# A fused attention, MLP and mixture-of-experts layer: routing weights by broadcast DMA and GpSimd instead of a selection matmul

## The chip, the cores and the metric

The kernel runs on one core of one Trainium2 chip. The metric is device microseconds of the whole program. TensorE multiplies matrices into PSUM, VectorE (DVE) and ScalarE (ACT) read and write PSUM and SBUF, GpSimd (POOL) reads and writes SBUF alone, and SyncE (SP) issues the DMAs. Each engine runs its own instructions in order and waits on semaphores for the others.

## The reference

The input is 8 sequences of 1024 tokens of 128 features. Each layer step computes, with a modulation by `c` ahead of either half:

```python
h = _layernorm(x) * (1 + ca) + sa
x = x + ga * attn_block(h)      # layernorm, q/k/v, elu+1, causal linear attention, out proj, layernorm, MLP 128-512-128
h = _layernorm(x) * (1 + cb) + sb
scores = sigmoid(h @ gate_w.T); s = scores + gate_bias
keep   = the 2 best of 4 groups of experts; idx = the 4 best experts within them
comb   = scores at idx, 0 elsewhere                       # [tokens, 16]
h1, h3 = einsum('td,eid->tei', h, w1), einsum('td,eid->tei', h, w3)
y = einsum('tei,edi,te->td', silu(h1) * h3, w2, comb)
z = silu(h @ ws1.T) * (h @ ws3.T) @ ws2.T                 # a shared expert
x = x + gb * (y + z)
```

All 16 experts are computed for every token, and `comb` weighs each expert's hidden values (64 per expert) before the down projection.

## The kernel before

The 8 sequences are taken in 8 steps. A step works on 4 tiles of 128 tokens of two sequences at once (`q` is 0 or 1, `W` = 512 columns each). Four steps are in flight in one call of `iteration(c, s, p, m)`: `m` gets its first layernorm, `p` its q/k/v, `s` its attention, MLP and routing, `c` its experts. The first iteration has no `c`, then come five full ones, one without `m`, one without `p` and `m`, and one with `c` alone. Every engine has the same skeleton, a loop over slots `n` = 0 to 19, into which the work of the other steps is laid by hand (`if s is not None and n == 11: ...`). That written order is the order of execution on each engine.

The experts go in 18 slots: for each `q`, 8 units of two experts (128 hidden rows) and a shared unit (`uu == UNITS`, slots 8 and 17). TensorE has float32r products of three matmuls each (`product`: high by high, low by high, high by low), so each operand exists as a high and a low part. For a regular unit `n`:

- `c_up`: first projection into `psA`, third into `psB` (the shared unit: one product into `psC`)
- `c_silu` on ScalarE: `g` = silu of `psA`
- `c_gu` on VectorE: `gu` = `psB` * `g` (L1062)
- `c_comb` on TensorE (L465): a matmul with the 0/1 matrix `sel` spreads the routing weights `combT` of the unit's two experts over the 128 rows, into `psC`
- `c_hidden` on VectorE: `hid` = `psC` * `gu` (L1071)
- `c_hi` on ScalarE (L669): the high part, `c_lo` on GpSimd (L807): the low part
- `c_down` on TensorE, two slots behind: product with `w2` into `psY`

In slot 6 (`MLP_SLOT`) TensorE runs the MLP of `s`: 8 products `a_f1` with a GELU each on ScalarE, 8 matmuls `a_f2`. The MoE input of `s` is made in slots 7 to 12: `a_X`, statistics `a_stats3`, `inv_std("X")` on GpSimd (its L768 is a power), `a_norm3` (L886), transposes `a_transpose3` (L319), `a_h2`, and the gate. The route, `a_route`, is a chain of 13 small links on VectorE in slots 13 to 17 (`score` L1011, `biased` L1013, `ge` L1022, `penalty` L1028, `comb` L1045). It ends in `parts`, eight transposes (`a_parts`) and the copy `a_combT`. Beside these VectorE has the attention's `a_mask` and `a_x1` (slots 0 to 3) and `p_elu` (L921, slot 11); GpSimd has `m_scale` and `m_shift` (L779, L783, slots 10 to 13), `a_h2lo` (L802, slots 16 and 1) and others. The first unit of the next step (`c_up(s, 0, None)`) is already run in slot 18. SP issues the loads of `x`, the copy of `X` to `Xo`, and the stores.

## Time and profile before

| | us |
|---|---|
| median of 3 runs | 753.9 (753.37 to 754.55) |
| the profiled execution | 752.92 |
| its span, first to last instruction | 751.0 |
| TensorE busy | 647.4 (86%) |
| VectorE busy | 528.6 (70%) |
| ScalarE busy | 396.1 (53%) |
| GpSimd busy | 380.0 (51%) |

Busy time of TensorE is modelled: matmuls are pipelined, and a row's duration overlaps the next row's. The clock column (PEclk) is the TensorE clock that was granted as a share of full speed. A row of a timeline names start, duration, engine, line and tiles, and in brackets how long the engine stood before it and what ended that.

### The profile page before, as it was taken

The numbers are of one execution on the slowest core, as the hardware profiler recorded it, in microseconds if no ns is written. First come the engines' busy times: TensorE is split into PE (matmuls) and PEld (weight loads), VectorE is DVE, ScalarE is ACT, GpSimd is POOL, SyncE is SP. The second block draws the span as 40 slices with busy tenths as digits, with TensorE's granted clock in tenths as the row PEclk, the third lists the DMA queues.
The fourth block names the chain that finished last, engine by engine and source line by source line (L and its number), as shares of the span: only waits on it lengthen the run. The fifth ranks groups of instructions, "written<-read, shape, count | busy, mean of one in ns | idle before, by whom it ended". The sixth has DMA issues, their size and how long they took to land.

```text
span 751.0 us, 9327 instructions
## 1 busy us (share of the span) xinstructions
PE 647.4 (86%) x2952; PEld 457.7 (61%) x2952; DVE 528.6 (70%) x1533; ACT 396.1 (53%) x697; POOL 380.0 (51%) x373
## 2 busy tenths in 40 slices
PE   4667669897999889897999889897999999799996
PEld 3444356566665666665665666666666766566674
DVE  7996366649883898649883898649882897368552
ACT  2514634674547735674547735674546642564443
POOL 2715243556553764456554754456554543445453
PEclk9556958999999999999999999999999999899998
DMA  8200010000120003000020003000010002000100
GB/s 244 57 1 0 29 56 1 0 1 14 40 61 1 0 14 99 1 1 14 31 69 0 2 14 100 0 0 16 22 50 0 1 15 71 0 2 14 43 14 15
DMA packets 29649, 20.92 MB, mean 28 GB/s; under 512 B 2144, under 2 KB 27680, under 8 KB 29600
## 3 DMA queue, kind: packets, MB, share of 16 engines
q1 hardware_dynamic: 29600, 20.33, 8.7%
q8 instruction: 24, 0.39, 0.2%
q14 instruction: 25, 0.20, 0.1%
HBM read 11.93 MB, written 4.19 MB: 21 GB/s over the span
## 4 chain that ended last, share of the span: by engine, by line
PE 52%; DVE 23%; ACT 12%; POOL 7%; issue 4%; DMA 1%; POOLq 0%; SPq 0%; DVEq 0%; ACTq 0%
PE psR L407 7%; DVE un L886 6%; PE psA L290 4%; PE psA L292 3%; PE psA L291 3%; ACT u L584 3%; PE psB L290 3%; POOL hid_l L807 3%; PE psB L291 3%; PE psB L292 3%; PE psY L290 3%; DVE hid L1071 3%; PE psR L380 3%; PE psC L465 2%; PE psR L319 2%
## 5 line engine op out<-in xcount | busy, mean ns | idle before, releaser
L807 POOL TENSOR_TENSOR hid_l<-hid,hid_h 128x512 fp32r<-128x512 f32 x144 | 186.3, 1294 | 265.7 <-ACT hid_h L669 265.1
L1062 DVE TENSOR_TENSOR gu<-psB,g 128x512 f32<-128x512 f32 x128 | 87.8, 686 | 133.7 <-ACT g L662 119.5
L662 ACT ACTIVATE g<-psA 128x512 f32<-128x512 f32 x128 | 75.7, 591 | 101.5 <-PE psA L292 100.9
L669 ACT ACTIVATE hid_h<-hid 128x512 fp32r<-128x512 f32 x144 | 90.2, 626 | 67.0 <-DVE hid L1071 60.3
L1071 DVE TENSOR_TENSOR hid<-psC,gu 128x512 f32<-128x512 f32 x128 | 87.8, 686 | 7.6 <-PE psC L465 5.2
L290 PE MATMUL psY<-hid_h,w_h 128*128 128x512 f32 x144 | 64.2, 446 | 8.9 <-POOL hid_l L807 8.4
L465 PE MATMUL psC<-combT,sel 128*128 128x512 f32 x128 | 58.1, 454 | 13.1 <-DVE hid L1071 10.7
L407 PE MATMUL psR<-gf,f 128*128 128x512 f32 x128 | 63.8, 592 | 0.0
L290 PE MATMUL psA<-h_h,w_h 128*128 128x512 f32 x128 | 62.5, 488 | 0.5
L291 PE MATMUL psY<-hid_h,w_l 128*128 128x512 f32 x144 | 58.0, 403 | 0.0
L292 PE MATMUL psY<-hid_l,w_h 128*128 128x512 f32 x144 | 57.7, 400 | 0.0
L290 PE MATMUL psB<-h_h,w_h 128*128 128x512 f32 x128 | 51.9, 406 | 2.2 <-DVE gu L1062 2.2
L292 PE MATMUL psA<-h_l,w_h 128*128 128x512 f32 x128 | 51.5, 402 | 0.0
L291 PE MATMUL psB<-h_h,w_l 128*128 128x512 f32 x128 | 51.2, 400 | 0.0
L291 PE MATMUL psA<-h_h,w_l 128*128 128x512 f32 x128 | 51.2, 400 | 0.0
L292 PE MATMUL psB<-h_l,w_h 128*128 128x512 f32 x128 | 51.1, 399 | 0.0
L319 PE MATMUL psR<-ident,un 128*128 128x128 f32 x128 | 20.4, 310 | 31.8 <-DVE un L886 31.8
L465 PEld LDWEIGHTS psC<-combT,sel 128*128 128x128 f32 x128 | 24.3, 190 | 36.5 <-DVE hid L1071 24.6
L584 ACT ACTIVATE u<-h,shift_h,rstd_h 128x128 f32<-128x128 f32 x64 | 26.1, 483 | 35.0 <-POOL shift_h L771 35.0
L319 PEld LDWEIGHTS psR<-ident,un 128*128 128x128 f32 x128 | 15.9, 157 | 41.3 <-DVE un L886 41.3
L290 PEld LDWEIGHTS psY<-hid_h,w_h 128*128 128x128 f32 x144 | 27.8, 193 | 20.2 <-issue 16.4
L290 PEld LDWEIGHTS psA<-h_h,w_h 128*128 128x128 f32 x128 | 24.7, 193 | 14.8 <-issue 4.9
(210 smaller groups left out, 1494.9 us busy)
## 6 DMA issues: line engine op xcount, KB each, us to landing
xa<-in_x SPq DMA_DIRECT2D x16, 256.0 KB, 3.4
xb<-in_x SPq DMA_DIRECT2D x16, 256.0 KB, 4.3
Xo<-X SPq DMA_DIRECT2D x8, 512.0 KB, 3.2
out<-o SPq DMA_DIRECT2D x16, 256.0 KB, 2.3
X<-in_w1T SPq DMA_DIRECT2D x1, 512.0 KB, 5.4
Xo<-in_w3T SPq DMA_DIRECT2D x1, 512.0 KB, 6.2
h2T<-in_w2T SPq DMA_DIRECT2D x1, 512.0 KB, 6.2
y<-in_sel SPq DMA_DIRECT2D x1, 512.0 KB, 5.8
```

The lines of the kernel that those rows point to most:

```text
L290: pe.matmul(out, w_h, x_h, start=start, stop=False)
L291: pe.matmul(out, w_l, x_h, start=False, stop=False)
L292: return pe.matmul(out, w_h, x_l, start=False, stop=stop)
L319: last = pe.transpose(bank[:, t * P:(t + 1) * P], src[:, t, :], ident[:, :])
L407: pe.matmul(psR[:, q, :], f2[:, j, :], gf[:, i % GF, :], start=(j == 0), stop=(j == FC - 1)).then_inc(f2_ps, 1)
L465: pe.matmul(psC[:, :], sel[:, uu, :], combT[:, q, :], start=True, stop=True).then_inc(comb_ps, 1)
L584: last = act.activation(dst[:, q, t, :], src[:, q, t, :], ACT.Identity, scale=rstd[name][:, k:k + 1], bias=shift[name][:, k:k + 1])
L662: act.activation(g[:, n % 2, :], psA[:, :], ACT.Silu).then_inc(silu_done, 1)
L669: act.activation(hid_h[rows, n % 3, :], hid[rows, n % 3, :], ACT.Copy).then_inc(hid_hi, 1)
L807: pool.tensor_tensor(hid_l[:, n % 3, :], hid[:, n % 3, :], hid_h[:, n % 3, :].bitcast(F32), ALU.subtract).then_inc(hid_lo, 1)
L1062: dve.tensor_tensor(gu[:, n % 2, :], psB[:, :], g[:, n % 2, :], ALU.mult).then_inc(gu_ready, 1)
L1071: dve.tensor_tensor(hid[:, n % 3, :], psC[:, :], gu[:, n % 2, :], ALU.mult).then_inc(hid_ready, 1)
```

## The change

- The routing weights are no longer spread by a matmul. The last link of the route writes `comb` in the order of the units, one transpose and one copy give `combT` (128 rows: unit, half, tile and expert of the pair), SP writes it to DRAM (`write_comb`), waits, and reads it back per unit, each half's row of 512 broadcast to 64 partitions, into a ring of four (`load_cb`, three units ahead).
- VectorE's `c_hidden` is one multiply, third projection by silu, into `hid`. GpSimd's new `c_weigh` multiplies `hid` by the weights into `hidc`. ScalarE takes the high part of `hidc`, VectorE the low part (`c_lo`).
- The third projection goes to `psB` and `psC` in turn, the shared unit's first product to `psA`.
- Down runs three slots behind (`LAG`), with four buffers of high and low parts.
- Several steps are laid into other slots: `aggregate("X")` and `inv_std("X")` one earlier, `a_norm3`, `a_transpose3`, `a_h2`, the gate and tanh one earlier, the route in slots 12 to 15 in 12 links, `m_norm` to 11 and 12, `m_scale` and `m_shift` to 12 to 15; in slot 7 silu comes ahead of `c_hi`.

```diff
+            def write_comb(s):
+                sp.wait_ge(combT_ready, s + 1)
+                sp.dma_start(a["comb_rows"][bass.ds(s, 1), :, :].rearrange("o p t -> (o p) t"), combT[:, :]).then_inc(comb_out, 16)
+                sp.wait_ge(comb_out, 16 * s + 16)
+            def load_cb(s, k):
+                unit = 2 * UNITS * s + k
+                if not isinstance(unit, int) or unit >= AHEAD:
+                    sp.wait_ge(hidc_ready, unit - AHEAD + 1)
+                cols = slice(k % UNITS * W, (k % UNITS + 1) * W)
+                for half in range(2):
+                    rows = slice(F * half, F * half + F)
+                    sp.dma_start(cb[rows, k % RING, :],
+                                 a["comb_units"][k // UNITS, half, bass.ds(s, 1), cols].rearrange("o t -> (o t)").partition_broadcast(F)).then_inc(cb_in[k % RING], 16)
...
                 if c is not None:
-                    for q in range(2):
-                        sp.wait_ge(out_ready, 2 * c + q + 1)
-                        sp.dma_start(rows_of(out_v, q, c), o[:, q, :, :]).then_inc(stored[q], 16)
+                    for k in range(AHEAD, 2 * UNITS):
+                        load_cb(c, k)
+                        if k == 2 * UNITS - 2:
+                            store_out(c, 0)
+                if s is not None:
+                    write_comb(s)
+                    for k in range(AHEAD):
+                        load_cb(s, k)
+                if c is not None:
+                    store_out(c, 1)
...
             def c_up(c, n, s):
-                if uu == UNITS:
-                    pe.wait_ge(hid_ready, 2 * ALLU * c + n)
-                    product(psC[:, :], w1_h[:, uu, :], w1_l[:, uu, :], h2_h[:, q, :], h2_l[:, q, :]).then_inc(w1_ps, 1)
-                    return
...
-                    pe.wait_ge(silu_done, 2 * ALLU * c + n - (uu == 0))
+                    pe.wait_ge(silu_done, 2 * ALLU * c + n)
+                    if uu == 0:
+                        pe.wait_ge(hid_ready, 2 * ALLU * c + n)
...
+                if uu == UNITS:
+                    return
+                if 2 * ALLU * c + n > 1:
+                    pe.wait_ge(hid_ready, 2 * ALLU * c + n - 1 - (uu < 2))
...
-            def c_comb(c, n):
-                pe.matmul(psC[:, :], sel[:, uu, :], combT[:, q, :], start=True, stop=True).then_inc(comb_ps, 1)
...
-            def c_lo(c, n):
-
-                pool.wait_ge(hid_hi, 2 * ALLU * c + n + 1)
-                pool.tensor_tensor(hid_l[:, n % 3, :], hid[:, n % 3, :], hid_h[:, n % 3, :].bitcast(F32),
-                                   ALU.subtract).then_inc(hid_lo, 1)
+            def c_weigh(c, n):
...
+                pool.wait_ge(cb_in[k % RING], 32 * (2 * UNITS // RING * c + k // RING + 1))
+                pool.wait_ge(hid_ready, 2 * ALLU * c + n + 1)
+                if 2 * ALLU * c + n > 2:
+                    pool.wait_ge(hid_lo, 2 * ALLU * c + n - 2)
+                pool.tensor_tensor(hidc[:, n % 3, :], hid[:, n % 2, :], cb[:, k % RING, :], ALU.mult).then_inc(hidc_ready, 1)
...
+                dve.wait_ge(w3_ps, 2 * UNITS * c + regular(n) + 1)
+                dve.tensor_tensor(hid[:, n % 2, :], bank_of(n)[:, :], g[:, n % 2, :], ALU.mult).then_inc(hid_ready, 1)
+            def c_lo(c, n):
+                dve.wait_ge(hid_hi, 2 * ALLU * c + n + 1)
+                rows = slice(0, P) if n % ALLU < UNITS else slice(F, P)
+                k = slot_of(c, n)
+                dve.tensor_tensor(hid_l[rows, k, :], hidc[rows, n % 3, :], hid_h[rows, k, :].bitcast(F32),
+                                  ALU.subtract).then_inc(hid_lo, 1)
...
-            route_slots = {13: (0, 3), 14: (3, 6), 15: (6, 9), 16: (9, 11), 17: (11, 13)}
+            route_slots = {12: (0, 3), 13: (3, 6), 14: (6, 9), 15: (9, 12)}
...
+                    if c is not None and n == MLP_SLOT:
+                        c_lo(c, n - 1)
                     if c is not None and 1 <= n < 2 * ALLU:
-                        c_gu(c, n)
+                        c_hidden(c, n)
+                    if c is not None and 1 <= n <= 2 * ALLU and n != MLP_SLOT:
+                        c_lo(c, n - 1)
```

## Rows read from the trace of the kernel before

**Rows 1.** The page, busy time, share of the span and instructions per engine.
```profile
PE 647.4 (86%) x2952; PEld 457.7 (61%) x2952; DVE 528.6 (70%) x1533; ACT 396.1 (53%) x697; POOL 380.0 (51%) x373
```

**Rows 2.** Busy time by stretch, one per iteration; clock, DMA share, GB/s last.
```profile
289.00:373.50 84.50, 75.85 (x365) 53.35 (x364) 63.73 (x185) 49.38 (x88) 47.52 (x46) 1.00 0.08 26
543.00:623.00 80.00, 75.03 (x365) 53.36 (x364) 55.58 (x151) 45.58 (x78) 37.81 (x34) 1.00 0.06 21
623.00:701.00 78.00, 70.37 (x312) 49.99 (x311) 50.52 (x142) 37.56 (x63) 35.17 (x32) 0.96 0.07 21
701.00:751.00 50.00, 41.82 (x170) 30.62 (x168) 23.93 (x35) 21.53 (x37) 24.50 (x19) 0.93 0.08 27
```

**Rows 3.** The same within one full iteration: MLP slot, slots 13 to 16.
```profile
312.50:326.50 14.00, 12.84 (x45) 8.12 (x44) 1.62 (x9) 10.30 (x15) 7.51 (x6) 1.00 0.00 1
...
351.40:366.70 15.30, 13.08 (x55) 9.31 (x53) 14.89 (x49) 6.04 (x10) 8.93 (x7) 1.00 0.06 18
```

**Rows 4.** Single lines of the route: shortest, median, longest duration in ns.
```profile
L1011 DVE TENSOR_SCALAR score<-th x8: 229/934/1199, 105.1 to 682.6; 128x128 f32<-128x128 f32 x8
...
L1013 DVE SCALAR_TENSOR_TENSOR biased<-th,gb_row x8: 279/1371/1379, 105.3 to 683.7; 128x128 f32<-128x128 f32 x8
...
L1022 DVE TENSOR_TENSOR ge<-ge,lower x8: 292/948/950, 106.4 to 685.8; 128x128 f32<-128x128 f32 x8
...
L1028 DVE TENSOR_SCALAR penalty<-rank x8: 181/1038/1044, 107.4 to 688.4; 128x32 f32<-128x32 f32 x8
...
L1045 DVE SCALAR_TENSOR_TENSOR comb<-marked,score x8: 291/960/971, 110.2 to 693.9; 128x128 f32<-128x128 f32 x8
```

**Rows 5.** Timeline of GpSimd, slot 13 of a full iteration: start, duration.
```profile
353.52 1.27 POOL L783 TENSOR_TENSOR h<-u,modr 128x512 f32<-128x512 f32 x1
```

**Rows 6.** Timeline of VectorE at the same time.
```profile
353.57 1.38 DVE L1013 SCALAR_TENSOR_TENSOR biased<-th,gb_row 128x128 f32<-128x128 f32 x1
```

**Rows 7.** Timelines of TensorE, ScalarE, VectorE at the last shared unit.
```profile
739.91 0.39 PE L291 MATMUL psC<-h_h,w_l 128*128 128x512 f32 x1
740.14 0.40 PE L292 MATMUL psC<-h_l,w_h 128*128 128x512 f32 x1
...
740.57 0.59 ACT L664 ACTIVATE g<-psC 64x512 f32<-64x512 f32 x1 [0.58 <-PE psC L292]
...
741.20 0.69 DVE L1058 TENSOR_TENSOR hid<-psC,g 64x512 f32<-64x512 f32 x1 [1.87 <-ACT g L664]
```

**Rows 8.** Timelines of VectorE and TensorE, slots 10 and 11.
```profile
339.62 3.18 DVE L886 TENSOR_SCALAR un<-X,mv_X,rstd_X 128x128 f32<-128x128 f32 x4
342.73 0.68 DVE L1062 TENSOR_TENSOR gu<-psB,g 128x512 f32<-128x512 f32 x1
...
342.86 1.09 PE L319 MATMUL psR<-ident,un 128*128 128x128 f32 x8 [2.27 <-DVE un L886]
```

**Rows 9.** Single line of the setup: a VectorE multiply with both inputs in SBUF.
```profile
L1123 DVE TENSOR_TENSOR u<-u,modr x1: 691/691/691, 14.3 to 14.3; 128x512 f32<-128x512 f32 x1
```

**Rows 10.** Groups by line: busy us, mean ns; idle before and releasers.
```profile
L669 ACT ACTIVATE hid_h<-hid 128x512 fp32r<-128x512 f32 x144 | 90.2, 626 | 67.0 <-DVE hid L1071 60.3 <-DVE hid L1058 6.3
...
L768 POOL TENSOR_TENSOR rstd_x<-ve_x,expo 128x8 f32<-128x8 f32 x16 | 26.3, 1642 | 0.0
```

**Rows 11.** Timeline of VectorE, first instruction of p_elu and what follows it.
```profile
344.05 0.86 DVE L921 SCALAR_TENSOR_TENSOR qT<-u,rqk 64x512 f32<-64x512 f32 x1
...
350.11 0.69 DVE L1062 TENSOR_TENSOR gu<-psB,g 128x512 f32<-128x512 f32 x1
```

**Rows 12.** Timeline of GpSimd, slot 1.
```profile
294.06 1.27 POOL L802 TENSOR_TENSOR h_l<-h2T,h_h 128x512 fp32r<-128x512 f32 x1 [1.79 <-DVE h_h L995]
```

**Rows 13.** DMA issues: KB each, median us from issue to landing.
```profile
xb<-in_x SPq DMA_DIRECT2D x16, 256.0 KB, 4.3
...
out<-o SPq DMA_DIRECT2D x16, 256.0 KB, 2.3
```

More of the change, by code:

```diff
@@ L176, in layer_kernel @@
         stored = [sem("stored0"), sem("stored1")]
+        comb_out = sem("comb_out")
+        cb_in = [sem(f"cb_in{slot}") for slot in range(RING)]
         st_done = {n: sem(f"stats_{n}") for n in stats}
@@ L551, in iteration @@
                         a_scores(None, p, 1)
-                    if c is not None and n >= 2 and not shared and not mlp:
-                        c_down(c, n - 2, s)
+                    if c is not None and n >= LAG and not shared and not mlp:
+                        c_down(c, n - LAG, s)
                     if s is not None and 1 <= n < TILES:
@@ L558, in iteration @@
                         p_v(p, 1)
-                    if c is not None and n == 12:
+                    if c is not None and n == 13:
                         c_yT(c, 0)
@@ L653, in a_combT @@
             def a_combT(s):
-                act.wait_ge(parts_ps, s + 1)
-                act.activation(combT[:, :, :], psR[:, :, :], ACT.Copy).then_inc(combT_ready, 1)
+                act.wait_ge(combT_ps, s + 1)
+                if not (isinstance(s, int) and s == 0):
+                    act.wait_ge(comb_out, 16 * s)
+                act.activation(combT[:, :], psR[:, 1, 0:P], ACT.Copy).then_inc(combT_ready, 1)
             def c_silu(c, n):
@@ L720, in iteration @@
                         p_u1T(p, 1)
-                    if c is not None and n == 4:
-                        c_hi(c, n)
                     if s is not None and n == 4:
@@ L747, in iteration @@
                         c_silu(s, 0)
+                    if s is not None and n == 17:
                         a_combT(s)
@@ L1235, in iteration @@
                         p_elu(p, 1)
-                    if s is not None and n == 10:
+                    if s is not None and n == 9:
                         a_norm3(s)
```

183 lines of the change are left out of this document (85 added, 98 removed).

## The prediction

> **What bounds the kernel now.** I read the busy times of the page first: TensorE 86%, VectorE 70% [rows 1]. That looks like a TensorE kernel, and the change takes work from TensorE; but a share is an average, so I cut the span by iteration. Five full iterations take 84.5 to 85 us each, the two draining ones 80 and 78, the last (MoE alone) about 50 [rows 2]. Inside a full one, TensorE is busy 12.8 of 14.0 us around the MLP slot, where VectorE has almost nothing (1.6 us), while in slots 13 to 16, where routing runs, VectorE is busy 14.9 of 15.3 us and TensorE 13.1 [rows 3]. So TensorE sets the pace in slots 1 to 6 and after slot 17, VectorE from about 8 to 17.
>
> The second thing to see is why VectorE is so full there. Its small instructions have two durations. The same five routing instructions take 0.18 to 0.29 us at their shortest and 0.93 to 1.37 at their median [rows 4]: 4.0 us more in sum per iteration. The timelines show who does it: `biased` starts at 353.57, when GpSimd has just started a 1.27 us instruction (353.52), and ends at 354.95, after it [rows 5, 6]. So an instruction of VectorE that reads two SBUF tensors (or copies within SBUF) waits for the whole GpSimd instruction that runs, then GpSimd's next waits for it, in turns. `gu` and `hid`, with one operand in PSUM, are never touched (0.69 at any time; [rows 7] has one).
>
> **The change part by part**, against the profiled execution (752.9 us, span 751.0; the median of the runs is 1.0 above it).
>
> *The routing matmul goes.* Matmuls of 512 columns start 0.23 us apart [rows 7]; their listed 0.39 overlaps. 128 of them are 29 us in all, 3.7 per full iteration, and seven transposes of eight another 0.9 (0.14 each, [rows 8]: eight in 1.09). It counts only where TensorE is the last: slots 6, 18, 19 and the transposes, −0.2 and −1.1 together.
>
> *The low part moves to VectorE, the product with the weights to GpSimd.* VectorE did gu + hid (0.69 each) and does hidden + low part: the same count, 32 against 32, plus two for the shared units. The low part now reads two SBUF tensors. Free it costs 0.69 [rows 9]; behind a GpSimd instruction up to 1.3 more. In a steady slot it is issued right behind `hidden`, 0.05 us ahead of the product that `hidden` releases, so it passes and the product waits. I take 0 for those and +0.6 for two per iteration that meet a longer GpSimd job (low parts 6 and 8, beside the 1.64 us power of a layernorm [rows 10]; no row shows such a pair; bounds 0 and 3.3).
>
> The Trainium skill (SBUF — State Buffer, "Who interferes with whom") has the loser of the pair that the two engines share fully blocked for the other's whole instruction, whatever its size; by that rule the power instruction blocks too, and the full iteration would be about 1 us longer than by my sum, 781 us in all. The trace agrees for 128x512 multiplies and does not show the power.
>
> *Routing in slots 12 to 15, beside the moved m_scale and m_shift.* Now GpSimd has two 1.27 us jobs in each of slots 12 to 14, the product (which has just won the turn) and m_scale or m_shift, and behind the low part VectorE's next instructions are links of the route. Score and biased in 12, two in 13, two in 14: six blocks of up to 1.25 = 7.5, against 4.0 now. Lower end: six at today's mean of 0.8, 4.8; or fewer met, 4.0. I take 6.2: +2.2 (0 to +3.5). Beside it p_elu now takes 6.06 us, 344.05 to 350.11, for four instructions of about 0.6 free [rows 11]; two GpSimd jobs meet it instead of three: −1.1.
>
> *Layernorm of X, transposes and gate one slot earlier.* Normalising four tiles took 3.18 us with two GpSimd jobs in it, and TensorE stood 2.27 us for it [rows 8]. It starts 1.5 us earlier and meets one job (2.65), so the transposes come near 340.8 instead of 342.86. But they now stand ahead of up(11), which had run before them: 340.8 + 1.1 transposes + 0.7 down + 1.4 up + 0.3 gives hidden(11) at 344.3, and its counterpart was at 342.7; p_elu starts 1.3 us later: +1.3. The gain of the earlier norm turns into a wait of `hidden`.
>
> *Shared unit in psA.* Its bank was psC, so the next first projection ran on. Now it waits until silu and product have read psA: last matmul starts at 740.14, silu 740.57, product ends 741.89 [rows 7], so 1.5 us after the matmul's own 0.23. After slot 8 VectorE's statistics cover it; if not, +1.5. After slot 17 nothing does: +1.5. One down more stands between there and the next iteration (three behind instead of two): 3 x 0.23 = +0.7.
>
> *Waits on the longer chain.* hidden, product 1.3, high part 0.63 [rows 10], low part: three slots for down are ample. But ScalarE now has hi(n) ahead of silu(n+1), and VectorE lo(n) ahead of its masks. In slot 2, product(1) stands behind h2lo on GpSimd, which ran from 294.06 to 295.33 [rows 12], so it starts there, high part at 296.6, low part at 297.3; mask and x1(2) queue behind that on VectorE, and the attention sums of slot 3 wait for them. TensorE has projections, transposes and a down ahead of those sums: +0.6 (0 to +2). In slot 7 silu now precedes hi: −0.3.
>
> *DMAs.* SP issues two loads of 128 KB per unit, three units ahead, some 6 us; landings of 256 KB take 2.3 to 4.3 us [rows 13]: hidden. At the turn of the iteration combT is written (2.3 as the out row) and read back (up to 4.3) between slot 17 and the first product, about 7 us later: hidden with little left, 0, at worst +2. These loads also stand behind the stores and x loads on SP's queue, with about 2 us in hand. Setup loses one 0.7 us cast and its load. The second bank for the third projection frees TensorE from `hidden`, which it needs only where VectorE is late; no gain counted.
>
> Full iteration: −0.2 −1.1 +0.6 +2.2 −1.1 +1.3 +1.5 +0.7 +0.6 −0.3 = +4.2, five of them +21. The one without m has no m_scale: +2.0. The one without p and m: +1.5. First: −1.5 (cast, transposes). Last: TensorE's 2.31 per unit would be 2.08, but with product, high and low part in turns I get 2.3; less an earlier low part at the end: −0.5. Sum +22.5: 775.4 profiled, 776 as a median.
>
> **Rivals.**
> 1. *TensorE's relief counts (faster).* If lows and links mostly fall between GpSimd's jobs, the blocked time stays at today's and TensorE paces everything: −4.6, +1.5, and the 2.27 stall gone, −5.4 per full iteration, −3 for the two others, −2.5 at the ends: 718 us. For it: 86% TensorE, and the route moved off slots 16, 17. Against it: VectorE at 14.9 of 15.3. It decides from the point where blocks per iteration fall under about 4 us.
> 2. *Weights late.* Write and read back cost over 7 us, or loads queue behind the x loads: product(0) or product(3) late by 1 to 2 us each iteration: 786. It decides if a landing exceeds 4 to 5 us.
> 3. *Clock.* TensorE's granted clock is 1.00 in a busy full iteration and 0.93 in the last one [rows 2]. With TensorE idle for another 8 us per iteration some stretches may fall to the lower level: 790.
> 4. *Balance*, relief and blocks cancel: 754.
>
> **How the numbers follow.** Forecast 0.50, rival 1 0.30, rival 2 0.08, rival 3 0.06, rival 4 0.06. The forecast's own range by its bounds is 758 to 792; with the rivals 724 to 798 holds eight in ten. Slower 0.50 + 0.08 + 0.06 = 0.64, faster 0.30, within 0.2% (what a measurement here can tell from no change) 0.06.
>
> **What would show it.** Right: full iterations near 88 to 89 us; `hid_l` on VectorE at 0.69 mostly; the links of slots 12 to 14 at 1.3 to 1.5 each; hidden of slot 11 waiting for TensorE; a 1.5 us hold of TensorE after each slot 17; x1(2) late behind a low part. Wrong: links at 0.3, or full iterations under 84; or a product waiting on its weights' DMA.

## The result, and the profile after

The changed kernel takes 809.8 us (median of 4 runs, 805.0 to 811.6) against 754.0 for the kernel before: a ratio of 1.073, 95% interval 1.071 to 1.075. The forecast was 776, slower, with a range of 724 to 798. The direction held, the time lies 12 us above the range. The profiled run took 810.1 us, span 808.3.

The page's busy times of the changed kernel, to be read against [rows 1]:

```profile
PE 636.7 (79%) x2768; PEld 447.8 (55%) x2768; DVE 551.9 (68%) x1555; ACT 388.1 (48%) x697; POOL 381.2 (47%) x357
```

TensorE has 184 matmuls and transposes less, yet only 11 us less busy time. The stretches of the span, cut at the second store of each iteration, show both things that went wrong (columns as in [rows 2]: the clock is the third number from the right):

```profile
211.44:305.61 94.17, 77.69 (x342) 54.70 (x341) 66.66 (x188) 48.27 (x88) 47.49 (x45) 0.91 0.22 68
305.61:398.50 92.89, 76.75 (x342) 54.30 (x341) 66.53 (x188) 48.15 (x88) 47.52 (x45) 0.93 0.23 69
398.50:491.28 92.78, 74.42 (x342) 51.76 (x341) 66.53 (x188) 47.93 (x88) 47.24 (x45) 0.94 0.23 69
491.28:585.46 94.18, 77.64 (x342) 54.67 (x341) 66.70 (x188) 48.27 (x88) 47.48 (x45) 0.91 0.24 68
585.46:677.28 91.82, 77.27 (x341) 55.06 (x340) 58.31 (x156) 44.70 (x78) 38.88 (x33) 0.90 0.20 64
677.28:760.82 83.54, 68.04 (x292) 48.73 (x291) 53.60 (x147) 37.14 (x64) 35.52 (x30) 0.93 0.22 69
760.82:805.58 44.76, 37.46 (x155) 27.24 (x153) 28.72 (x38) 22.43 (x37) 22.83 (x17) 1.00 0.33 102
```

A full iteration takes 92.8 to 94.2 us, where it took 84.5 [rows 2] and where I had forecast 88 to 89. Take the one that begins at 398.50. TensorE is idle in it for 92.78 - 74.42 = 18.4 us, against 84.50 - 75.85 = 8.7 before: 9.7 more. It is busy for 1.4 us less, where the removed matmuls should give more (an experiment below has the same 342 at clock 1.00: 70.4). The missing 4.0 us of relief are work done at a clock of 0.94 in the mean. In the iterations at 0.91 they are 7.2 us. The last iteration, the MoE alone at clock 1.00, is the only one that gained: 44.8 against 47.2 between the same stores.

**Where VectorE's time goes.** Six links of the route in the changed kernel, shortest, median and longest duration in ns, as in [rows 4]:

```profile
L1050 DVE TENSOR_SCALAR score<-th x8: 227/1315/1323, 101.9 to 737.6; 128x128 f32<-128x128 f32 x8
L1052 DVE SCALAR_TENSOR_TENSOR biased<-th,gb_row x8: 277/1382/1400, 102.0 to 738.9; 128x128 f32<-128x128 f32 x8
L1061 DVE TENSOR_TENSOR ge<-ge,lower x8: 278/1378/1385, 103.4 to 741.1; 128x128 f32<-128x128 f32 x8
L1063 DVE TENSOR_TENSOR gt<-gt,ge x8: 291/1237/1242, 103.7 to 742.5; 128x128 f32<-128x128 f32 x8
L1067 DVE TENSOR_SCALAR penalty<-rank x8: 876/1264/1275, 105.3 to 744.8; 128x32 f32<-128x32 f32 x8
L1071 DVE TENSOR_TENSOR cand<-biased,penalty x8: 293/1300/1319, 106.2 to 746.1; 128x128 f32<-128x128 f32 x8
```

The medians of all six are 1.24 to 1.38 us, 7.9 in sum. Free they take 0.18 to 0.29 (1.5 in sum, by the shortest here and in [rows 4]), so 6.3 us are blocked time. The four parts of `comb` took 1.37 us in the iteration from 398.50, for four times 0.20 (their median): 0.6 more. That makes 6.9 against 4.0 before [rows 4].

**Where TensorE waits.** Timeline of TensorE in the iteration from 398.50, the instructions that stood longest (in brackets the wait before them and who ended it):

```profile
408.49 1.06 PE L363 MATMUL psP<-ident,u 128*128 128x128 f32 x8 [2.32 <-DVE scT L968]
...
445.65 0.47 PE L334 MATMUL psA<-h_h,w_h 128*128 128x512 f32 x1 [1.50 <-DVE hidc L1097]
451.88 1.09 PE L363 MATMUL psR<-ident,un 128*128 128x128 f32 x8 [2.53 <-DVE un L925]
...
476.79 0.47 PE L334 MATMUL psY<-hid_h,w_h 128*128 128x512 f32 x1 [3.04 <-DVE hid_l L1106]
479.46 0.47 PE L472 MATMUL psR<-ident,comb 128*128 128x128 f32 x1 [0.68 <-ACT g L697]
481.45 0.76 PE L334 MATMUL psA<-h_h,w_h 128*128 128x512 f32 x1 [1.52 <-DVE hidc L1097]
```

The hold of psA behind the shared unit is there twice (445.65 and 481.45), the transposes of the third norm still wait 2.53 us (2.27 in [rows 8]), and two waits are new: 2.32 at the attention's transposes, and 3.04 at the down of slot 17. The first of these is a chain; timelines of GpSimd and VectorE just ahead of it:

```profile
403.70 1.27 POOL L835 TENSOR_TENSOR h_l<-h2T,h_h 128x512 fp32r<-128x512 f32 x1 [4.60 <-DVE h_h L1034]
404.94 2.52 POOL L847 TENSOR_TENSOR hidc<-hid,cb 128x512 f32<-128x512 f32 x2
...
406.93 1.08 DVE L1106 TENSOR_TENSOR hid_l<-hidc,hid_h 128x512 fp32r<-128x512 f32 x1 [2.70 <-ACT hid_h L706]
407.93 0.41 DVE L968 TENSOR_TENSOR scT<-psP,causal 128x256 f32<-128x256 f32 x1
```

GpSimd stands 4.60 us in front of `h_l` (h2lo), which needs VectorE's `h_h`, while product 1 is queued behind it. Then come h2lo, product 1 and the high part, and VectorE stands 2.70 us in front of low part 1 with the mask `scT` queued behind it, which TensorE needs.

**The clock.** The same stretch and the turn of the route, in pieces of 3 us:

```profile
403.00:406.00 3.00, 3.00 (x22) 2.07 (x18) 1.23 (x4) 0.00 (x0) 2.29 (x2) 1.00 0.98 279
406.00:409.00 3.00, 0.68 (x6) 0.55 (x6) 2.00 (x6) 1.74 (x3) 1.46 (x2) 1.00 0.66 178
409.00:412.00 3.00, 3.00 (x16) 1.97 (x14) 2.12 (x6) 1.09 (x2) 1.31 (x1) 0.60 0.31 92
...
475.00:478.00 3.00, 1.21 (x5) 1.06 (x6) 2.97 (x26) 0.18 (x1) 1.82 (x2) 0.98 0.00 0
478.00:481.00 3.00, 1.26 (x3) 0.24 (x2) 2.94 (x8) 1.04 (x2) 1.91 (x2) 0.50 0.00 0
481.00:484.00 3.00, 2.55 (x6) 2.10 (x7) 1.89 (x7) 2.21 (x5) 0.71 (x1) 0.50 0.03 8
```

At these two places TensorE waits, and when its work is there again it is granted 1.2 GHz instead of 2.4. That isn't so behind every wait. Around the third norm's transposes in the same iteration, behind 1.50 and 2.53 us of waiting, it keeps 2.4 GHz, and the eight transposes take 1.09 us as in [rows 8] (in three other full iterations, from 211 to 399 and from 491 us, the lower clock comes within 2 us of their start):

```profile
448.00:451.00 3.00, 1.35 (x6) 0.75 (x4) 2.34 (x5) 0.80 (x3) 2.86 (x4) 1.00 0.00 0
451.00:454.00 3.00, 2.12 (x14) 1.91 (x15) 2.11 (x4) 3.00 (x7) 1.29 (x2) 1.00 0.23 74
```

Two pairs of 128x512 matmuls from its timeline, the first at the lower clock, the second at the higher:

```profile
409.62 0.63 PE L335 MATMUL psY<-hid_h,w_l 128*128 128x512 f32 x1
410.04 0.63 PE L336 MATMUL psY<-hid_l,w_h 128*128 128x512 f32 x1
...
467.99 0.40 PE L335 MATMUL psY<-hid_h,w_l 128*128 128x512 f32 x1
468.23 0.39 PE L336 MATMUL psY<-hid_l,w_h 128*128 128x512 f32 x1
```

They start 0.42 us apart in the one and 0.24 in the other. So a wait can be paid twice: as itself, and in the work behind it. In pieces of 1 us, the four full iterations from 211 to 586 us have 5, 4, 2 and 5 stretches at the lower clock; the kernel before has 3 from 160 to 600 us.

To put a number to it for every run, I cut each span from 110 us on into pieces of 1 us. In a piece with granted clock g, the share 2 x (1 - g) is at 1.2 GHz. I take work to need twice its time there (1.75 times in the pairs above); so that share of the busy time, halved, is what the clock cost. The sum is 12.1 us for the kernel before and 50.2 for the changed one: 38 of the 57 us by which the span grew. Each of the 16 stretches counted above costs 1.3 to 2.3 us. What is left of the span without the sum is 738.9 and 758.1, 19.2 more, and the terms of the forecast summed to 22.5. This is an estimate, and rather an upper bound of the clock's share of the loss, since TensorE isn't the last at all of these places.

The Trainium skill (TensorE: Matmul & The Clock Gate, "HAM oscillation — how this bites in real kernels") describes a kernel in which TensorE falls back to 1.2 GHz in each tile behind its waits, and also counts half of the time at the lower clock as lost; the pieces above agree in kind.

### The profile page after: what moved, and what is told of

The parts are those of the page before. It is cut to its first block and busy times, and to the rows that moved or that the text cites. A ratio compares the mean times of both kernels' runs of the same rounds, so it can differ in the third digit from the quotient of the medians.

```text
span 808.3 us, 9399 instructions
## 1 busy us (share of the span) xinstructions
PE 636.7 (79%) x2768; PEld 447.8 (55%) x2768; DVE 551.9 (68%) x1555; ACT 388.1 (48%) x697; POOL 381.2 (47%) x357
## 5 line engine op out<-in xcount | busy, mean ns | idle before, releaser
L847 POOL TENSOR_TENSOR hidc<-hid,cb 128x512 f32<-128x512 f32 x128 | 187.1, 1465 | 217.3 <-issue 136.5
L706 ACT ACTIVATE hid_h<-hidc 128x512 fp32r<-128x512 f32 x144 | 90.3, 627 | 128.7 <-POOL hidc L847 126.9
L1106 DVE TENSOR_TENSOR hid_l<-hidc,hid_h 128x512 fp32r<-128x512 f32 x144 | 106.8, 741 | 54.1 <-ACT hid_h L706 53.4
L1100 DVE TENSOR_TENSOR hid<-psB,g 128x512 f32<-128x512 f32 x64 | 43.7, 682 | 86.5 <-ACT g L695 66.1
L334 PE MATMUL psA<-h_h,w_h 128*128 128x512 f32 x144 | 73.1, 508 | 33.2 <-DVE hidc L1097 24.7
L335 PE MATMUL psY<-hid_h,w_l 128*128 128x512 f32 x144 | 61.9, 430 | 0.0
L1100 DVE TENSOR_TENSOR hid<-psC,g 128x512 f32<-128x512 f32 x64 | 43.7, 683 | 22.6 <-PE psC L336 16.2
L835 POOL TENSOR_TENSOR h_l<-h2T,h_h 128x512 fp32r<-128x512 f32 x16 | 20.4, 1275 | 40.4 <-DVE h_h L1034 40.4
L336 PEld LDWEIGHTS psY<-hid_l,w_h 128*128 128x128 f32 x144 | 30.2, 210 | 7.6
L335 PEld LDWEIGHTS psY<-hid_h,w_l 128*128 128x128 f32 x144 | 30.4, 211 | 5.2 <-issue 1.4
L336 PEld LDWEIGHTS psA<-h_l,w_h 128*128 128x128 f32 x144 | 28.9, 201 | 7.0
```

What stands on the lines that cost most here:

```text
L334: pe.matmul(out, w_h, x_h, start=start, stop=False)
L335: pe.matmul(out, w_l, x_h, start=False, stop=False)
L336: return pe.matmul(out, w_h, x_l, start=False, stop=stop)
L706: act.activation(hid_h[rows, slot_of(c, n), :], hidc[rows, n % 3, :], ACT.Copy).then_inc(hid_hi, 1)
L835: pool.tensor_tensor(h2_l[:, q, :], h2T[:, q, :], h2_h[:, q, :].bitcast(F32), ALU.subtract).then_inc(h2lo, 1)
L847: pool.tensor_tensor(hidc[:, n % 3, :], hid[:, n % 2, :], cb[:, k % RING, :], ALU.mult).then_inc(hidc_ready, 1)
```

## The experiments

Five causes stood against each other: (1) turns, in which GpSimd's and VectorE's SBUF-only instructions block one another; (2) the chain through GpSimd and ScalarE, in which VectorE waits in order; (3) the hold of psA; (4) the clock as a cause of its own; (5) the DMAs of the weights. The expectations call them theory 1 to 5. "Left" is the profiled span less the time lost at the lower clock, worked out as above. Both columns are of the profiled execution, which can lie up to 7 us from the median (726.8 for tiny3, 817.9 for filler). m_tiny, weigh_tiny, tiny3, weigh_off and static_w leave part of the computation out. Of the parts of the change, the lag of three slots for the downs and the third projection's two banks weren't run alone.

| kernel | us | interval of the ratio to before | lost at the lower clock | left |
|---|---|---|---|---|
| before | 754.0 | | 12.1 | 738.9 |
| changed | 809.8 | 1.071 to 1.075 | 50.2 | 758.1 |
| m_tiny | 788.9 | 1.040 to 1.053 | 36.0 | 749.3 |
| weigh_tiny | 732.6 | 0.968 to 0.975 | 14.1 | 717.3 |
| tiny3 | 733.3 | 0.965 to 0.975 | 15.7 | 709.3 |
| weigh_off | 778.9 | 1.031 to 1.041 | 35.5 | 740.3 |
| static_w | 810.9 | 1.070 to 1.081 | 45.6 | 762.0 |
| h2lo | 809.4, 788.5 | | 61.9 | 745.7 |
| shared | 814.3 | 1.075 to 1.083 | 61.9 | 750.6 |
| filler | 813.4 | 1.077 to 1.083 | 48.1 | 767.7 |
| warm | 792.6 | 1.049 to 1.054 | 17.8 | 773.5 |
| weigh_dve | 795.2 | 1.047 to 1.059 | 43.7 | 746.0 |
| weigh_g | 834.8 | 1.102 to 1.110 | 64.2 | 765.6 |
| before_lo | 791.7 | 1.047 to 1.053 | 35.9 | 755.3 |
| before_reslot | 790.6 | 1.047 to 1.051 | 37.2 | 751.5 |
| before_route | 787.7 | 1.042 to 1.051 | 38.4 | 746.9 |
| before_m | 735.6 | 0.973 to 0.979 | 4.8 | 727.6 |
| m_back | 807.2 | 1.063 to 1.081 | 38.5 | 766.9 |
| route_back | 851.6 | 1.126 to 1.133 | 86.7 | 762.0 |
| warm_rb_h2lo | 834.2 | 1.100 to 1.113 | 70.4 | 762.0 |

**Scale and shift on 8 columns.**

```diff
-pool.tensor_tensor(u[:, q, :, :], u[:, q, :, :], ..., ALU.mult)
+pool.tensor_tensor(u[:, q, 0, 0:8], u[:, q, 0, 0:8], ob_row[:, 0:8], ALU.mult)   # slots 12 to 15; h likewise
```

> Left out: the scale and shift of the next tokens' first norm (GpSimd, slots 12 to 15) work on 8 of 512 columns, so the attention projections are computed from other values. Theory 1 (GpSimd's operations and VectorE's SBUF-only ones take turns, so that each route link in slots 12 to 14 stands at 1.24 to 1.38 us): four of the seven held-up links run at their free 0.6 to 0.7 us, 2.5 to 3 us off each of the five full iterations, 793 to 797 us. Theory 2 (VectorE's order: low part behind weighing and high part, slot 2 above all), theory 3 (the shared unit's hold of psA), theory 4 (lower TensorE clock by itself) and theory 5 (the weights' DMAs): 808 to 811, as the changed kernel.

788.9, 21 us off and 4 below theory 1's range; 14 of the 23 us of span are time lost at the lower clock. Two of the links in this kernel, of which one met the weighing and one the scale:

```profile
L1058 DVE SCALAR_TENSOR_TENSOR biased<-th,gb_row x8: 280/302/305, 103.5 to 712.4; 128x128 f32<-128x128 f32 x8
L1067 DVE TENSOR_TENSOR ge<-ge,lower x8: 282/1382/1391, 104.9 to 714.7; 128x128 f32<-128x128 f32 x8
```

**Weighing on 8 columns.**

```diff
-pool.tensor_tensor(hidc[:, n % 3, :], hid[:, n % 2, :], cb[:, k % RING, :], ALU.mult)
+pool.tensor_tensor(hidc[:, n % 3, 0:8], hid[:, n % 2, 0:8], cb[:, k % RING, 0:8], ALU.mult)
```

> Left out: the weighing multiplies 8 of 512 columns; the rest of hidc holds a constant, so the routed experts' part of the output is other numbers. Waits, DMAs, high and low parts stay. Theory 1 and theory 2 both say faster: the weighing's 1.0 to 1.6 us on GpSimd leaves the chain hidden, weigh, high, low (about 1 us per slot) and stands in nobody's way at the links: 6 to 8 us off each full iteration, 770 to 780 us. If only the moved m_scale and m_shift block the links, some 803. Theory 5 (DMAs) and theory 3: 806 to 811.

732.6: 77 us off, more than the 30 to 40 that both theories gave. 36 of them are time lost at the lower clock. The same two links, and an iteration:

```profile
L1052 DVE SCALAR_TENSOR_TENSOR biased<-th,gb_row x8: 278/1395/1404, 103.0 to 667.3; 128x128 f32<-128x128 f32 x8
L1061 DVE TENSOR_TENSOR ge<-ge,lower x8: 282/291/293, 104.3 to 669.5; 128x128 f32<-128x128 f32 x8
```

```profile
370.56:452.52 81.96, 70.44 (x342) 49.95 (x341) 59.54 (x188) 47.68 (x88) 30.15 (x44) 1.00 0.26 79
```

The two runs are mirror images: `biased` is free without the scale and blocked with it, `ge` the other way round. So the links meet one GpSimd instruction each, the weighing and the scale or shift in turn. VectorE's busy time per iteration falls from 66.5 to 59.5 us, and TensorE's 342 matmuls and transposes take 70.4 us at full clock. That is the yardstick used above.

**Three small weighings instead of one** (columns 0 to 8, 8 to 16, 16 to 24).

```diff
-pool.tensor_tensor(hidc[:, n % 3, :], hid[:, n % 2, :], cb[:, k % RING, :], ALU.mult)
+for i in range(3):
+    pool.tensor_tensor(hidc[:, n % 3, 8 * i:8 * i + 8], hid[...8 * i:8 * i + 8], cb[...8 * i:8 * i + 8], ALU.mult)
```

> Left out: as in the run with the weighing on 8 columns (732.6 us, 77 less), but GpSimd makes three such small operations per unit (395 ns each there, 1.2 us in all, about the time of the full weighing alone) and touches 24 of 512 columns. It keeps the weighing's place in the chain of a unit and takes away its traffic. If the 77 us came from turns with VectorE's operations (theory 1): 735 to 745 us. If they came from the chain hidden, weigh, high part, low part with VectorE waiting in order (theory 2): 780 to 800 us.

733.3. But the three took 0.77 us per unit and not 1.2 (98.2 us busy for 128 units), so this run keeps only about half of the weighing's place in the chain (1.46 us on the mean in the changed kernel). A small weighing took 0.52 us as the median in weigh_tiny, so some 0.25 us more of chain cost nothing that the scatter of 726.8 to 734.2 would show. It settles the split no further.

**Weighing out of the chain.**

```diff
-act.activation(hid_h[...], hidc[rows, n % 3, :], ACT.Copy)
+act.activation(hid_h[...], hid[rows, n % 2, :], ACT.Copy)   # waits for hid_ready; low part likewise from hid
```

> Left out: the routing weights have no effect on the output. The weighing runs in full on GpSimd with its DMAs and waits, but high and low parts are taken from the unweighed product, so that its 1.1 to 1.5 us is out of the chain and its traffic stays. Theory 1 (turns): little gain, 795 to 805 us. Theory 2 (chain): 745 to 765 us. Together with the run of three small operations this splits the 77 us.

778.9: 31 us off with all the traffic kept. (So that nothing is overwritten early, VectorE's product here also waits for the weighing of the unit before, 1.4 us in the whole span.) Neither theory alone held. If the two parts add, of the 77 us some 31 go with the weighing's place in the chain and the 46 others with its turns; "left" splits likewise, 18 of 41. That they add isn't shown: the 46 are a difference, and tiny3 couldn't test them by itself.

**Constant weights.** No write, no loads, no wait for them.

```diff
-                for k in range(AHEAD): load_cb(s, k)    # and write_comb(s), load_cb(c, k)
-pool.wait_ge(cb_in[k % RING], ...)
+pool.memset(cb[:, :, :], 0.25)
```

> Left out: the routing weights are neither written to memory nor read back; cb holds the constant 0.25 and the weighing waits for no DMA. Everything else stays. Theory 5 (weights come late: weigh(0) stood 6.55 us for its DMA in one iteration, cb(3) landed 6.6 us after its issue behind the x loads): 5 us or more off, 795 to 804 us. Theories 1 to 4: at most 2 us off, 807 to 810.

810.9, as the changed kernel. In its order of slots the DMAs cost nothing that can be measured, although one product waited 6.6 us for one:

```profile
POOL hidc L847 <- DMA cb<-comb_rows: 16.2, 3, 6.6
```

(Total us, times, longest, in the changed kernel.) Theory 5 is out.

**GpSimd's h2lo two slots later.**

```diff
-                    if c is not None and n == 1:
+                    if c is not None and n == 3:
                         a_h2lo(c, 1)
```

> One wait moved, nothing left out: GpSimd's h2lo of the second sequence stands in slot 3, behind weighings 1 and 2, instead of slot 1. Theory 2 (the stall of 2.70 us at low part 1 in slot 2, mask 3 late, TensorE 2.32 us at the attention's projections): 1.5 to 2.5 us off each of the six iterations with old tokens, 797 to 801 us. Theories 1, 3, 4, 5: within 1.5 us of 809.8.

Its two runs gave 809.4 and 788.5 us at granted clocks of 0.872 and 0.903, on either side of the expected range, so the time says little. The wait named in the expectation is gone: TensorE's waits for `scT` at the attention's transposes, 14.1 us in six times in the changed kernel, have no line left. The slower run, the only one with a trace, lost 61.9 us at the lower clock, and 745.7 are left, 12 less than in the changed kernel. That h2lo made this wait is shown; how much time moving it gains isn't.

**Shared unit in psB.** Its first projection, silu and product use psB, so that the next first projection is free.

```diff
-product(psA[:, :], ...).then_inc(w1_ps, 1)
+product(psB[:, :] if uu == UNITS else psA[:, :], ...).then_inc(w1_ps, 1)   # silu and product read psB
```

> Nothing left out: the shared unit's first projection goes to psB instead of psA, so that the next unit's first projection needn't wait for VectorE's multiply (holds of 1.50 us behind slots 8 and 17 in the changed kernel). Theory 3: 1.5 us off each of seven iterations for slot 17, some for slot 8, 794 to 801 us. If the hold is covered by what TensorE waits for next: 806 to 811 us.

814.3, 4.5 us slower. The waits behind the shared unit fell from 24.7 to 12.4 us, now at the third projection, but 12 us more were lost at the lower clock. Left are 750.6, 7.5 less. The hold is a real wait, and halving it gained nothing: by these numbers the clock took it back.

**Dummy matmuls in slots 12 to 16.** Four of 128x512 per slot, wherever TensorE stood.

```diff
+if c is not None and s is not None and 12 <= n <= 16:
+    for _ in range(4):
+        pe.matmul(psR[:, 1, :], w1_h[:, 0, :], h2_h[:, 1, :], start=True, stop=True)
 c_down(c, n - LAG, s)
```

> Nothing left out: TensorE makes four further 128x512 matmuls (0.23 us each at 2.4 GHz) in each of slots 12 to 16, into a bank that is free there. Theory 4 (part of the loss is that TensorE, idle at the route, is granted 1.2 GHz for stretches: 0.91 to 0.94 over full iterations instead of 0.98 to 1.00): granted clock up to 0.96 or more in the full iterations and 795 to 807 us. If the clock only follows the loss: 810 to 830 us, as the further matmuls delay the downs by up to 0.9 us per slot.

813.4, and the clock at 0.894. They stood ahead of the downs of slots 12 to 16 and not ahead of the long waits (slots 3, 10, 17 and 18), and left the clock where it was. That they delayed the downs was expected and is not shown by itself.

**Dummy matmuls ahead of the waits.**

```diff
+def warm(count, bank, seen):
+    pe.wait_ge(hid_ready, seen)
+    for _ in range(count):
+        pe.matmul(bank[:, 0:2 * P], w1_h[:, 0, :], w1_h[:, 2:4, :]...)   # nobody reads it
...
+if full and p is not None and n == 3:
+    warm(10, bank_of(4), 2 * ALLU * c + 3)
```

> Nothing left out: TensorE makes 128x256 matmuls that nobody reads, into a bank that is free, straight ahead of the waits in which it stands in a full iteration (10 ahead of the attention's transposes in slot 3, 6 ahead of the first projections of slots 9 and 15, 10 ahead of the third norm's transposes, 8 and 6 around the down of slot 17, 8 ahead of the first projection of the next tokens). Each is shorter than the wait that it fills. Theory 4 (the lower granted clock is a cause: 50 us of busy time are lost at it in the changed kernel against 12 before): 778 to 795 us, with fewer stretches at 1.2 GHz. If it is none: 808 to 815 us.

792.6: 17 us faster by adding 54 matmuls to each iteration. A full iteration:

```profile
301.17:391.49 90.32, 78.26 (x396) 57.96 (x395) 66.66 (x188) 48.16 (x88) 47.67 (x45) 0.98 0.23 70
```

The clock is 0.98 instead of 0.91 to 0.94, and 17.8 us are lost at the lower level instead of 50.2. So theory 4 holds as a cause of its own: nothing else in the kernel was made faster. The fills give back 32 us of clock and cost 15 ("left" is 773.5 instead of 758.1), so what is shown of the clock's price is at least the 17 us between; the 38 above stay an estimate.

**Weighing on VectorE, low parts on GpSimd.** Their engines exchanged.

```diff
-pool.tensor_tensor(hidc, hid, cb, ALU.mult)      dve.tensor_tensor(hid_l, hidc, hid_h, ALU.subtract)
+dve.tensor_tensor(hidc, hid, cb, ALU.mult)       pool.tensor_tensor(hid_l, hidc, hid_h, ALU.subtract)
```

> One part of the change undone, nothing left out: weighing on VectorE straight behind the product (in the place of the second multiply of the kernel before), low parts on GpSimd as before; weights by DMA, banks, slots and the lag of three stay. Theory 2 (VectorE waits in order behind GpSimd and ScalarE for each unit): all of that wait is gone and TensorE keeps the relief of the combine matmuls, 730 to 748 us, faster than the kernel before. Theory 1 alone (two engines take turns on every SBUF-only operation): GpSimd's low part (1.29 us) now meets a weighing that reads SBUF where the kernel before read PSUM, and m_scale and m_shift still meet the links: 765 to 785 us.

795.2 (790.4 to 802.8). The group of the weighing on VectorE (busy us, mean ns | idle before):

```profile
L1109 DVE TENSOR_TENSOR hidc<-hid,cb 128x512 f32<-128x512 f32 x128 | 143.3, 1119 | 2.7
```

1.12 us on the mean for an instruction that takes 0.69 free [rows 9], 55 us in all. Before, the second multiply read its weights from PSUM and was never touched (0.69). VectorE's wait in order is gone (53.4 us at the low parts in the changed kernel; they are GpSimd's here), and the weighing stands in turns at most units. Both ranges were missed; the turns are theory 1's mechanism, at a higher price than it gave.

**Weighing of g instead of the product**, beside the third projection, VectorE's multiply a slot later.

```diff
-dve:  hid  = bank_of(n) * g       pool: hidc = hid * cb     (slots n, n + 1; low part slot n + 1)
+pool: hid  = g * cb               dve:  hidc = bank_of(n) * hid   (slots n, n + 1; low part slot n + 2)
```

> Nothing left out: GpSimd multiplies the weights into g (ScalarE's silu) instead of into the product, beside the third projection; VectorE's one multiply comes a slot later and the low part two slots behind. The weighing is out of the chain product, high, low, and VectorE waits in order for nobody's work of the same slot; traffic and DMAs stay. From the earlier runs: the chain is worth 31 us (778.9 with the weighing out of it), the turns stay. Theory 1: 772 to 785 us. Theory 2, if waits in order were what made the turns dear: 745 to 765 us.

834.8, worse than anything expected. The wait at the low parts is gone (1.0 us for 53.4). But VectorE's product now waits for the weighing itself, 111.5 us in all, no less than the 108.7 that it waited for silu and TensorE in the changed kernel, and the low parts take 0.91 us on the mean instead of 0.74. What TensorE meets is the hold of psA behind the shared unit: 47.0 us instead of 24.7, up to 5.4 at once. 14 of the 21.5 us of span are time lost at the lower clock. Both theories missed this, and which of the moved waits makes the hold longer was not taken apart.

**Parts alone, on the kernel before.** First the low parts on VectorE, one slot behind:

```diff
-pool.tensor_tensor(hid_l, hid, hid_h, ALU.subtract)
+dve.tensor_tensor(hid_l, hid, hid_h, ALU.subtract)   # behind c_gu(c, n)
```

> The kernel before with one part of the change alone, nothing left out: low parts on VectorE, one slot behind, in order behind the first multiply; GpSimd has none of them left. Theory 1 (GpSimd's 128x512 operations beside VectorE's SBUF-only ones are what costs): VectorE gains 18 x 0.69 = 12.4 us of work per iteration and has 20.8 idle there, GpSimd's 186 us of traffic is gone and the route links run free: 740 to 762 us. Theory 2 (waiting in order for ScalarE's high part is what costs): 775 to 800 us.

791.7. A full iteration, and the third norm's instruction:

```profile
482.23:573.59 91.36, 81.24 (x365) 57.78 (x364) 71.77 (x203) 49.75 (x88) 24.16 (x28) 0.91 0.08 24
```

```profile
L878 DVE TENSOR_SCALAR un<-X,mv_X,rstd_X 128x128 f32<-128x128 f32 x32 | 31.1, 1032 | 0.1
```

The time is in theory 2's range, but not by its mechanism: VectorE waited 1.7 us in the whole span at the low parts. Its load is what grew, 71.8 of busy time against 63.7 [rows 2] in an iteration where it already set the pace in the middle; the third norm above took 23.2 us (mean 786 ns) before. GpSimd's relief didn't pay for it. 24 of the 40 us of span are time lost at the lower clock.

Then the moved slots alone:

```diff
-norm 3 in slot 10, transposes 11, gate 12; route_slots = {13: (0, 3), 14: (3, 6), 15: (6, 9), 16: (9, 11), 17: (11, 13)}
+norm 3 in slot 9, transposes 10, gate 11; route_slots = {12: (0, 3), 13: (3, 6), 14: (6, 9), 15: (9, 13)}
-m_norm in slots 8, 9; scale and shift in slots 10 to 13
+m_norm in slots 11, 12; scale and shift in slots 12 to 15
```

> The kernel before with the moved slots alone, nothing left out: third norm, its transposes, the gate and the route one slot earlier, the route in four slots instead of five, the next tokens' norm, scale and shift in slots 11 to 15. Theory 1: m_scale and m_shift, moved from slots 10 to 13 to 12 to 15, now meet the route's links beside GpSimd's low parts (with the weighing this pair cost 21 us): 760 to 772 us. If the moves are harmless by themselves: 748 to 756 us.

790.6, 37 us slower than before. That is as much as the low parts, and outside either expectation. Next come the two halves of the moves apart, first the last two lines of that edit alone:

> The kernel before, only the next tokens' first norm in slots 11 and 12 and its scale and shift in slots 12 to 15 instead of 8 to 13. Theory 1 (GpSimd's scale and shift beside the route's links, and their turns stretch VectorE's order): 768 to 785 us. If the third norm's moves are what cost the 37 us: 752 to 757 us.

735.6: 18 us faster than the kernel before, ratio 0.976 (0.973 to 0.979), and the fastest of the kernels that leave nothing out. Theory 1 had the sign wrong here. An iteration:

```profile
260.26:341.49 81.23, 75.67 (x365) 53.34 (x364) 61.01 (x185) 49.05 (x87) 46.99 (x47) 1.00 0.08 27
```

The scale and shift no longer stand beside the third norm: its group falls from 23.2 us to 15.8 (mean 786 to 557 ns), TensorE waits 0.38 us for it instead of 2.27 [rows 8], and its busy time stays at that of [rows 2] at clock 1.00. Nor do they stand beside `p_elu`, whose four instructions take 3.3 us in that iteration (334.92 to 338.19) instead of 6.06 [rows 11]. The links beside which they now stand were blocked by GpSimd's low parts anyway: from `score` to `cand` one iteration of either kernel has 3.2 and 3.1 us of blocked time.

Its first two lines alone:

> The kernel before, only the third norm, its transposes, the gate and the route one slot earlier and the route in four slots. Theory 1: 753 to 762 us. If the third norm's moves are what cost the 37 us: 775 to 792 us.

787.7, 34 us slower. Windows of 4 us around the third norm's transposes, which wait 2.19 us:

```profile
344.00:348.00 4.00, 2.56 (x9) 1.16 (x7) 3.28 (x13) 3.58 (x10) 3.11 (x5) 1.00 0.01 4
348.00:352.00 4.00, 3.14 (x11) 2.40 (x11) 2.19 (x4) 3.39 (x7) 2.56 (x3) 0.55 0.00 0
352.00:356.00 4.00, 4.00 (x15) 3.05 (x14) 0.63 (x1) 1.80 (x3) 1.21 (x2) 0.59 0.00 0
```

and the kernel before at the same place, where they wait 2.27:

```profile
338.00:342.00 4.00, 2.58 (x10) 1.51 (x9) 3.68 (x4) 3.00 (x8) 3.86 (x4) 1.00 0.00 0
342.00:346.00 4.00, 3.14 (x18) 2.75 (x19) 3.93 (x7) 3.07 (x6) 3.13 (x3) 1.00 0.00 0
```

The busy times of the stretch with the wait are the same, 2.56 and 2.58 of 4 us. In the one kernel the clock is 0.55 behind it, in the other 1.00. 26 of the 34 us are lost at the lower clock. But the kernel before has it both ways too. Of its five full iterations, the wait in front of these transposes (2.26 to 2.29 us) is followed by the lower clock in three and by none in two. Two iterations after the one above:

```profile
507.00:511.00 4.00, 2.58 (x10) 1.51 (x9) 3.66 (x4) 3.01 (x8) 3.86 (x4) 1.00 0.02 6
511.00:515.00 4.00, 3.13 (x12) 2.84 (x13) 3.93 (x7) 2.57 (x5) 3.13 (x3) 0.58 0.01 2
```

So it isn't the slot that decides. Why the same wait tips the clock in one iteration and not in another, these rows don't say.

**The same two moves taken back on the changed kernel.**

```diff
-m_norm in slots 11, 12; scale and shift in slots 12 to 15
+m_norm in slots 8, 9; scale and shift in slots 10 to 13
```

> The changed kernel with the next tokens' norm, scale and shift back in slots 8 to 13, nothing left out. Theory 1: as good as the small ones (788.9 us), 785 to 797 us, since they meet no link then, some of it given back where they meet the third norm and the low parts. If the third norm's moves are what costs: 805 to 812 us.

807.2, within the scatter of the changed kernel, where theory 1 gave 785 to 797. What the links no longer meet the third norm does: its group takes 22.4 us instead of 15.5.

```diff
-norm 3 in slot 9, transposes 10, gate 11, a_combT 17; route_slots = {12: (0, 3), 13: (3, 6), 14: (6, 9), 15: (9, 12)}
+norm 3 in slot 10, transposes 11, gate 12, a_combT 18; route_slots = {13: (0, 3), 14: (3, 6), 15: (6, 9), 16: (9, 11), 17: (11, 12)}
```

> The changed kernel with third norm, transposes and gate back in slots 10 to 12, the route in slots 13 to 17 and the weights' transpose in slot 18, nothing left out. If the early route carries the loss, as on the kernel before: 775 to 790 us, with the weights' trip of some 6 us still hidden by what lies ahead of the first weighing. If the weights now come late (the rival of late weights): the first weighing waits 3 to 6 us for its DMA in each iteration, 800 to 820 us.

851.6: 42 us slower, where the same move back on the kernel before is 34 us faster. Its waits (total us, times, longest):

```profile
POOL hidc L847 <- DMA cb<-comb_rows: 42.9, 12, 11.4
...
PE psA L334 <- DVE hidc L1097: 43.8, 15, 4.9
```

The first weighing comes late by its DMA (42.9 us instead of 16.2), and the shared unit's product in slot 17, behind two links, holds psA for up to 4.9 us (43.8 in sum instead of 24.7). The changed kernel needs the early route. Some 36 of the 40 us of span are time lost at the lower clock.

The edits of route_back, h2lo and warm together (without the fill around `a_combT`):

> The kernel with the route back in its slots, with GpSimd's h2lo in slot 3 and the fills ahead of TensorE's waits (the one around the weights' transpose left out), nothing of the computation left out. If the three gains add: 765 to 778 us, still slower than before, which is what GpSimd's weighing and VectorE's low parts cost by themselves. If the clock is the greater part of all three and they overlap: 780 to 792 us.

834.2. Fills and moved wait together gain 17 us on route_back, as the fills alone did on the changed kernel, but what the late route loses stays. Gains found one by one didn't add.

## Why the prediction was wrong in size

*The route's matmul.* Right in the place: at full clock TensorE's busy time is 5.4 us less (75.85 to 70.44; I had 4.6), and hardly any of it shortened an iteration.

*Low parts 6 and 8 beside the power, +0.6.* Wrong, 0. Timelines of GpSimd and VectorE in slot 7:

```profile
440.89 1.65 POOL L801 TENSOR_TENSOR rstd_x<-ve_x,expo 128x8 f32<-128x8 f32 x1
...
441.90 0.68 DVE L1106 TENSOR_TENSOR hid_l<-hidc,hid_h 128x512 fp32r<-128x512 f32 x1
```

The low part starts 1.0 us into the power and takes 0.68. In slot 4 one starts 0.09 us into it and takes the same:

```profile
416.10 1.64 POOL L801 TENSOR_TENSOR rstd_x<-ve_x,expo 128x8 f32<-128x8 f32 x1
...
416.19 0.68 DVE L1106 TENSOR_TENSOR hid_l<-hidc,hid_h 128x512 fp32r<-128x512 f32 x1
```

The Trainium skill (SBUF — State Buffer, "Who interferes with whom") has such a pair blocked for the whole instruction. This measurement differs from it, and it decides. In the steady slots the low part passed as forecast: 0.68 us, with the weighing starting some 0.2 us behind it and taking 1.6 instead of 1.3.

*Links blocked, +2.2.* Six blocks as foreseen, of 6.3 us in all where I took 6.2. `comb` was left out, 0.6 more, so the difference to before was +2.9 and not +2.2, within my bounds. The mirror runs m_tiny and weigh_tiny show the mechanism as stated. `p_elu` took 4.9 us (456.37 to 461.27) instead of 6.06, the −1.1 of the forecast.

*p_elu, norm and transposes.* Right: the product of slot 11 waited 1.51 us for TensorE, the +1.3. Wrong: the norm took 2.06 us, better than the 2.65 forecast, but started only at 449.76, behind the power that makes its own inverse deviation (448.09 to 449.73), so the transposes waited 2.53 us and not less than the 2.27 before. The moves alone cost 34 us on the kernel before, most of it clock.

*Shared unit, +1.5.* The hold is 1.52 to 1.67 us behind slot 17, as sized. That VectorE's statistics cover it behind slot 8 was wrong: another 1.50 there, the size that the forecast gave for that case.

*Slot 2, +0.6 (0 to 2).* The chain was followed rightly to the low part; then I took TensorE to have work ahead of the sums for all but 0.6 us. Its transposes in slot 3 need the bank that the mask frees, so it stood 2.32. h2lo shows it.

*Down of slot 17.* Not in the forecast: low part 14, behind the last links on VectorE, kept TensorE 1.5 to 3.0 us.

*DMAs, 0.* Right (static_w).

*The sum.* The iteration from 398.50 has 9.7 us more of idle TensorE; my +4.2, and the 4.6 of relief that was to end in idle time, make 8.8. Less the 5.4 us of relief it grew by 4.3 without the clock, and the clock's 4.0 make the measured 8.3. So the sum without the clock was about right, and not each of its terms. That is in part luck: the second hold, slot 2 and the down of slot 17 add some 6 us that I hadn't counted, and which terms came cheaper wasn't taken apart.

*The range.* "758 to 792" doesn't follow from its own bounds. The lower ends of low parts, links and slot 2 give 759, but their upper ends (3.3, 3.5 and 2) give 803, and 810 with the hold behind slot 8. The first still misses the measured 809.8; the second just holds it, without the clock that made it.

*Rival 3, clock, 790 with a chance of 0.06.* This is the step that failed. The prediction had 8 us more of idle TensorE in each iteration in the rival's own text, and a row of the profile with 0.93 in the one emptier iteration; yet it set the lower clock as an alternative to the forecast, priced at 14 us, instead of as its consequence, and the forecast itself has it at nothing. It cost up to 38 by the estimate above: 4.0 to 7.2 us in each full iteration, and more in the one without next tokens (91.8 us with clock 0.90, 80.4 before; I had +2.0, it was +11.4). warm shows that it is a cause, worth at least 17. That the cost came to 38 and not to 14 no row of before could have told.

*Rival 1, 718.* It was to decide from the point where blocks per iteration fall under about 4 us. With the weighing's turns gone they do: `biased`, `gt` and `cand` are blocked for 3.2 us in an iteration, and the time is 732.6. That run has the weighing out of the chain as well, so it doesn't test the threshold alone.

## What to carry to other kernels

Where TensorE works near its full clock and a change adds waits to it, a wait has two prices: itself, and the work behind it at the lower clock. Here a stretch at the lower clock cost 1.3 to 2.3 us, about as much as a wait itself. Not every wait pays it, and these rows can't tell which will, so give it a range. Look first at whether dummy matmuls ahead of the wait win that back (here 17 us). A multiply moved from an operand in PSUM to one in SBUF, or to GpSimd, takes part in the turns of the two engines, and their places beside one another count more than their number: moving four GpSimd instructions (and ScalarE's norm ahead of them) by two to three slots gained 18 us on the kernel before. Parts of a change in a hand-made order don't add: the earlier third norm and route cost 34 us on one kernel and saved 42 on the other, so each order has to be measured as a whole.

## What the runs showed of the hardware that I had not expected

Stretches of 4 us with the same busy time of TensorE and the same wait were followed by different clocks, within one run of one kernel: in the kernel before, 2.58 us busy around a wait of 2.27 and of 2.29 us, then 1.00 and 0.58. GpSimd's 1.65 us power on 128x8 leaves a VectorE instruction with two SBUF operands alone (0.68 us, even when it starts 0.09 us behind the power), where a 128x512 multiply holds one up to 1.1 us more (`biased`, 0.28 and 1.38). Two runs of h2lo spread with the clock: 809.4 and 788.5 us at 0.872 and 0.903.
